# Two-layer graph network on one core: layer 0 gathers by three products of 64 columns, and VectorE reads small operands from PSUM

## The edit

In layer 0 the three parts of a tile's table go through three products of 64 columns that sum into one PSUM region (`JOINT` is False for layer 0), in place of one of 128 and one of 64 columns; VectorE then adds once per unit, not twice. Layer 0's gather so uses one bank of each half of `ps_g`. The two banks that this frees hold the row of numbers and the copies of the columns (`ps_b[0]`), and the prefix sums (`ps_b[1]`), which had shared a bank with the projections and been copied to SBUF. In layer 1, whose gather is as it was, the row of numbers lies in `ps_p[1]`. The node transposes of layer 0's start move from `ps_b` to `ps_r`.

```diff
-JOINT = (True, True)
+JOINT = (False, True)
...
-        prefix_rows = sb("prefix_rows", [P, NODE_COLS])
-        col_copies = sb("col_copies", [P, 64])
...
+        ps_prefix = ps_b[1][:, 0:NODE_COLS]
...
-        col_ps = [col_copies[:, s * 32:(s + 1) * 32] for s in range(2)]
+        col_ps = [ps_b[0][:, WINDOW + s * 32:WINDOW + (s + 1) * 32] for s in range(2)]
...
         iota = prm("iota")
+        iota_rows = [ps_b[0][:, 0:WINDOW], ps_p[1][:, 0:WINDOW]]
...
             def prefix(m, s):
 
                 pe.wait_ge(col_summed, m + 1)
-                pe.wait_ge(evacuated_n, evacuated(m, 6) - 16)
-                if not isinstance(m, int) or m >= AHEAD:
-                    pe.wait_ge(plain_staged, plain_chunks(m - (AHEAD + 1), NPC - 2))
-                pe.matmul(ps_p[s][:, 0:NODE_COLS], lower_b[:, :], col_sum[:, :], start=True, stop=True).then_inc(prefixed, 1)
+                pe.wait_ge(prefix_spread, m)
+                pe.matmul(ps_prefix, lower_b[:, :], col_sum[:, :], start=True, stop=True).then_inc(prefixed, 1)
...
-                if c == 1:
-                    pe.wait_ge(prefix_used, m + 1)
-                else:
-                    pe.wait_ge(evacuated_n, evacuated(m, c - 2) if c else evacuated(m, 7) - 16)
-                    if c == 0 and (not isinstance(m, int) or m >= AHEAD):
-                        pe.wait_ge(plain_staged, plain_chunks(m - (AHEAD + 1), NPC - 1))
+                pe.wait_ge(evacuated_n, evacuated(m, c - 2) if c >= 2 else evacuated(m, 7 - c) - 16)
+                if c < 2 and (not isinstance(m, int) or m >= AHEAD):
+                    pe.wait_ge(plain_staged, plain_chunks(m - (AHEAD + 1), NPC - 1 - c))
...
-                dve.tensor_tensor(col_match[:, :, :], iota[:, 1:NODE_COLS + 1].unsqueeze(1).broadcast_to([P, BUCKET, NODE_COLS]),
+                dve.tensor_tensor(col_match[:, :, :], iota_rows[0][:, 1:NODE_COLS + 1].unsqueeze(1).broadcast_to([P, BUCKET, NODE_COLS]),
...
-            def copy_prefix(m, s):
+            def slots(m, s, used=True):
                 dve.wait_ge(prefixed, m + 1)
-                dve.tensor_copy(prefix_rows[:, :], ps_p[s][:, 0:NODE_COLS]).then_inc(prefix_used, 1)
...
-                dve.tensor_tensor(counted[:, 0:BUCKET, 0:NODE_COLS], prefix_rows[:, :].unsqueeze(1).broadcast_to([P, BUCKET, NODE_COLS]),
+                dve.tensor_tensor(counted[:, 0:BUCKET, 0:NODE_COLS], ps_prefix.unsqueeze(1).broadcast_to([P, BUCKET, NODE_COLS]),
                                   col_match[:, :, :], ALU.mult).then_inc(prefix_spread, 1)
...
             def match_dst(layer, step, slot, nt, rel, width):
-                dve.tensor_tensor(dst_match[:, slot, 0:nt, 0:width], iota[:, 0:width].unsqueeze(1).broadcast_to([P, nt, width]),
+                dve.tensor_tensor(dst_match[:, slot, 0:nt, 0:width], iota_rows[layer][:, 0:width].unsqueeze(1).broadcast_to([P, nt, width]),
...
-            dve.memset(col_copies[:, :], -1.0).then_inc(counted_set, 1)
+            dve.memset(ps_b[0][:, WINDOW:WINDOW + 64], -1.0).then_inc(counted_set, 1)
             dve.wait_ge(par_landed, 16)
+            dve.tensor_copy(iota_rows[0], prm("iota")).then_inc(consts_set, 1)
...
+            dve.wait_ge(rows_ready[1], NG)
+            dve.tensor_copy(iota_rows[1], prm("iota")).then_inc(consts_set, 1)
+            dve.wait_ge(consts_set, 7)
             start_acc(1)
```

More of the change, by code:

```diff
@@ L420, in build @@
         prefixed = sem("prefixed")
-        prefix_used = sem("prefix_used")
         col_summed = sem("col_summed")
@@ L882, in copy_turned @@
                 act.activation(hT[layer][:, j // 2:(j + m) // 2, :],
-                               ps_b[g % 2][:, 0:512].rearrange("f (q p) -> f q p", p=P)[:, 0:m // 2, 0:NODE_P],
+                               (ps_r, ps_b)[layer][g % 2][:, 0:512].rearrange("f (q p) -> f q p", p=P)[:, 0:m // 2, 0:NODE_P],
                                ACT.Copy).then_inc(turn_copied[layer], 1)
@@ L1169, in turn @@
                 for i in range(m // 2):
-                    last = pe.transpose(ps_b[g % 2][:, i * P:i * P + NODE_P],
+                    last = pe.transpose((ps_r, ps_b)[layer][g % 2][:, i * P:i * P + NODE_P],
                                         xc[layer][:, j + 2 * i:j + 2 * i + 2, :].rearrange("p h d -> p (h d)"),
@@ L1384, in _ @@
             pe.matmul(ps_w[:, 0:1], prm("iota", 1), prm("ones", 1)[:, 0:1], start=True, stop=True).then_inc(iota_turned, 1)
-            pe.wait_ge(consts_set, 5)
+            pe.wait_ge(consts_set, 6)
             pe.wait_ge(w_landed, 96)
@@ L1595, in sum_columns @@
                     dve.tensor_reduce(col_sum[:, :], col_match[:, :, :].rearrange("p t j -> p j t"), AX_X, ALU.add).then_inc(col_summed, 1)
-            def copy_prefix(m, s):
+            def slots(m, s, used=True):
                 dve.wait_ge(prefixed, m + 1)
-                dve.tensor_copy(prefix_rows[:, :], ps_p[s][:, 0:NODE_COLS]).then_inc(prefix_used, 1)
-            def slots(m, s, used=True):
-                dve.wait_ge(prefix_used, m + 1)
-                dve.tensor_tensor(counted[:, 0:BUCKET, 0:NODE_COLS], prefix_rows[:, :].unsqueeze(1).broadcast_to([P, BUCKET, NODE_COLS]),
+                dve.tensor_tensor(counted[:, 0:BUCKET, 0:NODE_COLS], ps_prefix.unsqueeze(1).broadcast_to([P, BUCKET, NODE_COLS]),
                                   col_match[:, :, :], ALU.mult).then_inc(prefix_spread, 1)
@@ L1740, in dense_turn @@
                         match_src(g, gn, p, MATCHED_AT[u])
-                    if more and u == 1:
-                        copy_prefix(m + AHEAD, 1 - s)
                     bucket_step(layer, g, p, u, at + u, (par + u) % 2)
@@ L1820, in _ @@
             dve.tensor_scalar(iota_p[:, 1:2], ps_w[:, 0:1], 1.0, None, ALU.add).then_inc(consts_set, 1)
-            dve.wait_ge(consts_set, 4)
+            dve.wait_ge(consts_set, 5)
             dve.tensor_scalar(lower_b[:, :], prm("iota"), iota_p[:, 0:1], None, ALU.is_gt).then_inc(consts_set, 1)
@@ L1833, in _ @@
                 rank_in_row(m, m)
-                copy_prefix(m, m)
                 slots(m, m, used=False)
@@ L1867, in _ @@
                 if step == 5:
-                    copy_prefix(2, 0)
                     slots(2, 0)
```

## The computation

```python
h = maximum(layernorm(x), 0)
msg = relu(h[src] + edge_attr16 @ W_edge.T + b_edge)          # layer 0
agg = segment_sum(msg, dst, 6250)
x = x + relu(batchnorm((h + agg) @ W1.T + b1)) @ W2.T + b2
h = maximum(layernorm(x), 0)
Y = relu(concat(h[src], edge_attr64) @ M_W.T + M_b)           # layer 1
x = x + relu(concat(h, segment_sum(Y, dst, 6250)) @ U_W.T + U_b)
```

## Baseline

| | |
|---|---|
| median of 3 runs | 3669.73 us (3669.11 to 3672.34) |
| profiled execution | 3670.66 us, span 3668.7 us |
| busy, whole span | PE 63%, DVE 51%, ACT 20%, POOL 62% |
| 230 to 2560 us (layer 0's loop, 2330 us) | PE 1459.92, DVE 1007.12, ACT 417.53, POOL 1519.36 us busy; granted clock 0.58; DMA share 0.62 |
| 2700 to 3600 us (layer 1's loop, 900 us) | PE 633.01, DVE 633.23, ACT 213.97, POOL 562.88 us busy; granted clock 0.80; DMA share 0.65 |

### Profiler output for the unedited kernel

The page is one execution under the profiler, slowest core; times in us unless marked ns, Lnnn a source line. Parts: engine busy times, 40 slices in busy tenths (PEclk is TensorE's granted clock), DMA queues, the critical chain, the costliest instruction groups (busy, mean ns, idle before and its releaser), DMA issues.

```text
span 3668.7 us, 60974 instructions
## 1 busy us (share of the span) xinstructions
PE 2309.3 (63%) x19647; PEld 1863.5 (51%) x19647; DVE 1862.2 (51%) x2944; ACT 740.5 (20%) x1745; POOL 2271.0 (62%) x2185
## 2 busy tenths in 40 slices
PE   3445666666656666656666666664557667677775
PEld 3244555555545555545555545543445555555554
DVE  5444534454445344443444444443467777676674
ACT  1311111111111111121111111111242222222221
POOL 5645666666666666666666666655335666666564
PEclk9766655555555555565555555565667887777786
DMA  6755665666666656665566656753546766576671
GB/s 199 215 153 169 184 196 170 190 175 195 181 175 177 199 168 191 173 198 169 169 186 194 176 169 182 189 143 103 147 113 156 178 163 171 146 178 156 159 176 45
DMA packets 695286, 621.65 MB, mean 169 GB/s; under 512 B 495876, under 2 KB 605432, under 8 KB 690736
## 3 DMA queue, kind: packets, MB, share of 16 engines
q1 hardware_dynamic: 604152, 403.49, 42.2%
q0 software_dynamic: 69440, 107.94, 10.9%
q10 hardware_dynamic: 21624, 109.32, 8.6%
HBM read 351.93 MB, written 268.62 MB: 169 GB/s over the span
## 4 chain that ended last, share of the span: by engine, by line
another core or an unknown queue 30%; PE 22%; issue 21%; DVE 20%; ACT 3%; DVEq 2%; DMA 1%; ACTq 1%; POOL 0%; SPq 0%; POOLq 0%
PE ps_p L1205 6%; PE ps_p L1272 5%; DVE arena L1676 4%; PE ps_w L1272 4%; DVE arena L1688 4%; PE ps_g L1255 4%; DVE arena L1691 3%; PE ps_g L1256 2%; DVE ranking L1603 1%; DVE src_rest L1661 1%; ACT plain_e L921 1%; DVE rank L1607 1%; DVE col_sum L1595 1%; DVE equal L1576 1%
## 5 line engine op out<-in xcount | busy, mean ns | idle before, releaser
L798 POOL DMA_INDIRECT gathered_rows<-node_table_l,plain_slot x1116 | 1177.4, 1055 | 687.1 <-issue 329.9
L768 POOL DMA_INDIRECT edge_store<-side,slot_idx x1054 | 1085.9, 1030 | 628.0 <-issue 392.8
L1205 PE MATMUL ps_p<-w_both,side 80*128 80x128 f32 x3228 | 770.4, 402 | 368.1 <-issue 178.5
L1205 PEld LDWEIGHTS ps_p<-w_both,side 80*128 80x128 f32 x3228 | 662.3, 296 | 446.4 <-issue 289.6
L1676 DVE TENSOR_TENSOR arena<-par,dst_rel 128x1024 f32<-128x1024 f32 (+1 forms) x476 | 525.5, 1104 | 672.2 <-remote 596.8
L979 ACT ACTIVATE arena<-arena 128x512 f32<-128x512 f32 (+1 forms) x616 | 366.4, 595 | 2426.9 <-remote 1144.4
L1272 PE MATMUL ps_w<-arena 128*64 128x128 f32 (+1 forms) x5708 | 619.5, 354 | 196.0 <-issue 143.6
L1272 PEld LDWEIGHTS ps_w<-arena 128*64 128x64 f32 x5708 | 441.8, 195 | 314.8 <-issue 265.2
L1688 DVE TENSOR_TENSOR arena<-ps_g,arena 128x512 f32<-128x512 f32 (+1 forms) x476 | 298.8, 628 | 551.0 <-remote 455.3
L1272 PE MATMUL ps_p<-arena 128*64 128x128 f32 x3332 | 325.6, 325 | 136.2 <-issue 58.2
L1255 PE MATMUL ps_g<-tab,src_rest 125*128 125x128 bf16 x1292 | 231.9, 274 | 226.2 <-DVE src_rest L1661 156.6
(11 more groups left out here) (139 smaller groups left out, 2065.7 us busy)
## 6 DMA issues: line engine op xcount, KB each, us to landing
edge_store<-zeros SPq DMA_DIRECT2D x34, 3300.0 KB
arena<-edge_store SPq DMA_DIRECT2D x34, 1650.0 KB
side<-attr SPq DMA_DIRECT2D x172, 256.0 KB
arena<-edge_store SPq DMA_DIRECT2D x34, 1056.0 KB
src_rest<-mark_rows ACTq DMA_DIRECT2D x34, 832.0 KB
src_store<-src_rest SPq DMA_DIRECT2D x34, 832.0 KB
arena<-edge_store SPq DMA_DIRECT2D x34, 594.0 KB
plain_store<-plain_e SPq DMA_DIRECT2D x35, 512.0 KB
```

Source lines behind the costliest of these rows:

```text
L768: pool.indirect_dma_start(out=store, in_=stage[:, c, i, :], in_offset=None, out_offset=bass.IndirectOffsetOnAxis(ap=slot_idx[:, s, t + i:t ...
L798: pool.indirect_dma_start(out=rows[s][:, i, :], out_offset=None, in_=table[layer], in_offset=bass.IndirectOffsetOnAxis(ap=plain_slot[:, s, ...
L1205: last = pe.matmul(ps_p[bank][:, i * P:(i + 1) * P], attr_buf[:, slot, e:e + P], w_both[:, :], start=True, stop=True)
```

## Measured

The edit cost 1.7% of the run time.

The changed kernel takes 3736.86 us (median of 8 runs, 3728.43 to 3743.69) beside 3673.0 us of the kernel before: a ratio of 1.0173, 95% interval 1.0159 to 1.0187. It is 64 us slower.

A forecast was written before the change was run, and what follows sets the result against it. It took layer 0 to decide, with no engine full, GpSimd nearest and VectorE and TensorE waiting for each other. 3670 - 95 - 7 - 44 + 83 gave about 3607 us; predicted 3605, range 3500 to 3725 us.

The forecast's parts named there:

- VectorE's second addition goes: Layer 0's gather: dropping the second addition of each unit frees about 2.8 us a turn of the waits, 95 us.
- GpSimd's transfers no longer stretched: Layer 0: with the row of numbers in PSUM, scatters and plain gathers quicken, 1.3 us a turn counted, 44 us saved.
- prefix sums and column copies: The copy of the prefix sums goes, about 7 us saved.
- 50 more products a turn: TensorE in layer 0: streaming costs nothing, but issue of added products and weight loads loses 2.4 us a turn, 83 us.
- The rival: Layer 0: TensorE's issue gaps bound it, removed VectorE passes only become waiting, near 3753 us; slower given 0.29.

## Review

### Why the prediction was wrong

The prediction said 3605 us, in a range of 3500 to 3725 us, and faster with a chance of 0.62. The kernel took 3736.86 us, 1.0173 of the time before. Its sum had four terms; the runs give each its size. Times of different sets of runs are compared as ratios to the kernel before; "the new gather alone" is the kernel before with three products of 64 columns and one addition, and nothing in PSUM that wasn't there:

| Term | foretold | measured | how |
|---|---|---|---|
| VectorE's second addition goes | -95 us | about -30 us | three products with two additions 1.0102, with one addition 1.0025 of the time before |
| GpSimd's transfers no longer stretched | -44 us | +51 us, all effects of the row together | the new gather alone 3726.53 us, with layer 0's row in PSUM 3777.13 us, same runs of the kernel before |
| prefix sums and column copies | -7 us | nothing resolved | with them and layer 1's row in PSUM 1.0159, without 1.0154 |
| 50 more products a turn | +83 us | about +38 us | one product split in two in the kernel before: 1.0102 |

The measured terms add up to +59 us, of the 64 us by which the kernel got slower.

**The main cause** is the term with the wrong sign: layer 0's row of numbers in PSUM. Added alone to the new gather it takes the kernel from 1.0017 to 1.0154 of the time before, 51 us, and the full change stands at 1.0159. Taken out of the full change it gives back somewhat less, 31 to 36 us (from 1.0159 to 1.0173 down to 1.0076). In the trace GpSimd's scatters do get shorter, 1058 to 969 ns, but over 1870 us of layer 0's loop the idle time of the summing products that waits for nothing visible goes from 137.5 to 258.3 us. GpSimd's wait for those sums goes from 66.2 to 182.2 us.

**The failed step** was to read GpSimd's stretched transfers as time that part of the path would give back, 44 us, since GpSimd came nearest to full. By the kernel's semaphores GpSimd's transfers in layer 0 wait for TensorE's sums; its shorter instructions brought longer waits for them, and 51 us were lost besides. The first half of the step held: the stretch came with the comparison's two SBUF operands. The Trainium skill states this in its GPSIMD Engine Reference, section Specifications: GpSimd shares its SBUF interfaces with VectorE and contends with instructions that have two SBUF inputs. The trace agrees (1.68 us beside such a comparison, 0.96 us beside one with the row in PSUM). What followed from taking the stretch away was not in the prediction.

**The saved addition** was counted at its whole share of the chain of waits, 2.8 us a turn. It gave back about 30 / 34, 0.9 us a turn. Over 1870 us of the loop VectorE was busy for 806.60 us with two additions and for 710.68 us with one: about 96 us of work went, and most of it became idle time. A share of the chain is what a step holds now, not what its removal frees.

**The third products** were taken as free to stream and dear to issue, and that was right in kind: the same 192 columns in three products instead of two cost 38 us. The size was too high. It was scaled from idle time by issue as if all of that were lost, but with one product split in two the pauses (steps of more than 0.35 us in TensorE's queue that wait for nothing) grew from 33.6 to 42.9 us in a pass of two turns, and the pass only from 147.8 to 151.4 us. Semaphore increments on the same queue, which touch no array, cost 21 us for half as many instructions, 12 ns each beside 11. That fits a price for the instruction and not for the columns.

**The rival** that the prediction named, additions saved in vain and the whole price of the products paid, gave 3753 us and came close, but by another sum: products and addition nearly cancel.

The time needs no interplay of the two edits. With the row in PSUM and only two products a tile (the third part of the table left out) the kernel took 1.0040 of the time before, 15 us more. The terms above, -30 for the addition and +51 for the row, make 21 us, before the fewer columns are counted, so the row seems to cost about as much there. It is the pauses that rise most with both edits: 36.3 us in a pass with the row and two products, 34.9 to 42.9 us with three products and the row in SBUF, 52.3 to 57.6 us with both. The added pauses are therefore not shown to be what costs the time.

**What stays open** is how the row costs time. With it in PSUM GpSimd's scatters follow each other more quickly (1289 ns from start to start in place of 1377, gather alone), TensorE pauses more, and its granted clock is 0.58 in place of 0.61, its summing products 406 ns in place of 364. Which of these leads is not shown. Short memsets between GpSimd's transfers, meant to slow them, left their pace at 1273 ns (1272 without them) and the time at 1.0195, so the pace as the link is not tested. The size of the row's cost is open too. With layer 0's row back in SBUF the rest of the full change took 1.0076, above the new gather alone at 1.0017 to 1.0025: some 0.5% belongs to the remaining edits when the row is in SBUF, and with the row in PSUM it doesn't show.

### What to carry to other kernels

Before you relieve an engine, look at what paces it: GpSimd was 62% busy and its instructions 7% longer than after the change, but its transfers are ordered behind TensorE's sums, and shorter instructions bought longer waits. Don't take idle time without a visible wait for lost time: the row in PSUM added 14 us of pauses to a pass of the loop, and the pass grew by 2.5 us (150.5 to 153.0). When you split a product on a queue that already pauses, count instructions as well as columns: here each added instruction cost about as much as an empty semaphore increment. When several edits are made together, add them one at a time: the new gather alone looked free because +38 and -30 us nearly cancel in it, and the row on top of it showed the loss. And look in the trace whether an edit that should slow an engine did slow it.

### What the runs showed of the hardware that was not expected

TensorE's pauses (steps of its queue without a wait) gather at multiples of 0.70 us: of the 665 pauses in 13 passes of the changed kernel's loop 254 lie at 0.7 us, 109 at 1.4 us and 72 at 2.1 us (each to 0.1 us). They don't follow the clock in one direction: in the changed kernel they take 37% of the time at the full granted clock (2.4 GHz) and 36% at half of it (1.2 GHz), in the kernel before 38% and 20%, with the new gather alone 18% and 28%. The DMA view of the kernel after, 530 to 2400 us, lists these queues:

```profile
q1 hardware_dynamic: 271436, 226.95, 44.0%
q0 software_dynamic: 37238, 64.94, 12.0%
q10 hardware_dynamic: 8379, 39.71, 6.7%
```

No packet of an instruction queue is among them, though the page of the same run lists some over the whole span:

```profile
q8 instruction: 43, 0.70, 0.1%
q14 instruction: 30, 0.25, 0.0%
```

So a fetch that this profile would show is not the cause. The Trainium skill, Runtime: NRT & Kernel Launch, section Instruction fetch mechanics, says that an engine streams its instructions over a DMA queue of its own and that issue mostly hides it. No run here shows what fills the pauses.

VectorE's comparison of 1024 float32 elements takes the same time with its row in PSUM as in SBUF, 1222 and 1224 ns.
